# Transpositions by DMA in a graph stage, and two experts' results added by VectorE

## The edit

First stage: the hidden rows after SiLU are split into fp16 halves before they are transposed (ScalarE and VectorE read SBUF instead of PSUM), SyncE issues one DMA transposition of 128 x 1024 fp16 (256 KB) per tile from SBUF to SBUF, and the second product runs five tiles behind the hidden product instead of three. The hidden products have four PSUM banks instead of two; the adjacency's transpositions and the residual come one group earlier and later, and the loads of a group are issued between the transpositions. Last stage: VectorE adds the two weighted rows (128x128 fp32), after its subtraction for a later tile, and TensorE makes one product with the identity where it made two.

```diff
         A_XN = [a2.take(PER, D) for _ in range(2)]
+        A_TURNED = [a2.take(2 * CH, P, dt=F16) for _ in range(PER)]
         A_XH = [a2.take(PER, D, dt=F16) for _ in range(2)]
...
         A_H = [a2.take(HID) for _ in range(4)]
-        A_HH = [a2.take(CH, P, dt=F16) for _ in range(2)]
-        A_HL = [a2.take(CH, P, dt=F16) for _ in range(2)]
+        A_HALVES = [a2.take(2, HID, dt=F16) for _ in range(2)]
         A_JUNK = [a2.take(HID, dt=F16) for _ in range(2)]
...
         S_ROWB = a2.take(n_rows - ROWS_A)[0:2, :]
-        M_ROWB = a2.take(n_rows - ROWS_A, dt=F16)[0:2, :]
+        M_ROWB = late.take(n_rows - ROWS_A, dt=F16)[0:2, :]
         assert a2.at <= WORK_A
...
         D_WEIGHTED = [d.take(TOPK, 2, NODES) for _ in range(2)]
+        D_ADDED = [d.take(P) for _ in range(2)]
         D_NORM = [d.take(PER, D) for _ in range(2)]
...
         load = [sem("load_even"), sem("load_odd")]
+        turned = [sem(f"A_turned_{t}") for t in range(PER)]
         store = [sem("store_even"), sem("store_odd")]
...
             "h", "sq", "seps", "rs", "norm",
-            "silu", "hT", "hT_hi", "hT_lo",
+            "silu", "h_hi", "h_lo",
             "y", "x1")}
...
             "copied", "copied_half", "h", "hi", "lo",
-            "y", "yw", "sum",
+            "y", "yw", "added", "sum",
             "mv", "veps", "rstd", "nb", "norm",
...
-            over_groups(sp, a_load, 4, 0)
+            def a_turn(g, t):
+                n = g.tile(t)
+                sp.wait_ge(A["h_lo"], n + 1)
+                reached(sp, A["y"], n - 3)
+                sp.dma_start(A_TURNED[t], A_HALVES[t % 2].rearrange("p a b -> p (a b)"), transpose=True).then_inc(turned[t], 16)
+
+            def a_body(g):
+                for t in range(PER):
+                    g2, t2 = behind(g, t, 2)
+                    if g2.live():
+                        a_turn(g2, t2)
+                    if t == 1 and g.plus(3).live():
+                        a_load(g.plus(3))
+
+            for n in range(3):
+                a_load(Group(0, n))
+            for n in range(GROUPS + 1):
+                a_body(Group(0, n))
...
-                        nc.scalar.activation(A_JUNK[t % 2], PS[:, 2 + t % 2, :], ACT.Square, scale=UNSCALE * HID ** -0.5,
+                        nc.scalar.activation(A_JUNK[t % 2], PS[:, 2 + t, :], ACT.Square, scale=UNSCALE * HID ** -0.5,
                                              accum_out=A_SS[t % 2]).then_inc(A["sq"], 1)
-                    if t == 0 and g.plus(1).live():
-                        adj_hi(g.plus(1))
+                    if t == 3 and g.plus(2).live():
+                        adj_hi(g.plus(2))
                     g1, t1 = behind(g, t, 1)
...
                         n = g2.tile(t2)
-                        act.wait_ge(A["hT"], n + 1)
-                        reached(act, A["y"], n - 1)
-                        nc.scalar.activation(A_HH[t2 % 2], PS[:, 4 + t2 % 2, :].rearrange("p (a b) -> p a b", b=P), ACT.Copy).then_inc(A["hT_hi"], 1)
+                        act.wait_ge(A["silu"], n + 1)
+                        before, tb = behind(g2, t2, 2)
+                        reached(act, turned[tb], before.n * 16 + 16)
+                        nc.scalar.activation(A_HALVES[t2 % 2][:, 0], A_H[t2], ACT.Copy).then_inc(A["h_hi"], 1)
                     if t == 0 and g.plus(1).live():
...
             agg_hi(Group(0, 0))
+            adj_hi(Group(0, 1))
             over_groups(act, a_body, 2, 1)
...
                         dve.wait_ge(A["rs"], n + 1)
-                        reached(dve, A["hT"], n - 3)
-                        nc.vector.scalar_tensor_tensor(A_H[t1], PS[:, 2 + t1 % 2, :], A_RS[t1 % 2][:, 0:1], RMSW[:],
+                        reached(dve, A["h_lo"], n - 3)
+                        nc.vector.scalar_tensor_tensor(A_H[t1], PS[:, 2 + t1, :], A_RS[t1 % 2][:, 0:1], RMSW[:],
                                                        ALU.mult, ALU.mult).then_inc(A["norm"], 1)
...
                         a_agglo(up)
-                    if t == 1 and up.live():
+                    if t == 0 and up.live():
                         a_adjlo(up)
...
                         n = g2.tile(t2)
-                        dve.wait_ge(A["hT_hi"], n + 1)
-                        reached(dve, A["y"], n - 1)
-                        nc.vector.tensor_tensor(A_HL[t2 % 2], PS[:, 4 + t2 % 2, :].rearrange("p (a b) -> p a b", b=P), A_HH[t2 % 2], ALU.subtract).then_inc(A["hT_lo"], 1)
+                        dve.wait_ge(A["h_hi"], n + 1)
+                        nc.vector.tensor_tensor(A_HALVES[t2 % 2][:, 1], A_H[t2], A_HALVES[t2 % 2][:, 0], ALU.subtract).then_inc(A["h_lo"], 1)
                     if t == 1 and up.live():
                         a_deg(up)
-                    if t == 3 and g.plus(-1).live():
-                        a_out(g.plus(-1))
+                    if t == 1 and g.plus(-2).live():
+                        a_out(g.plus(-2))
                     if isinstance(g.n, int) and g.n == GROUPS and t == 0:
...
             a_agglo(g0)
-            over_groups(dve, a_body, 2, 1)
+            over_groups(dve, a_body, 2, 2)
...
                 dve.wait_ge(DD["y"], n + 1)
-                reached(dve, DD["sum"], n - 1)
+                reached(dve, DD["added"], n - 1)
                 w = WTOP[:, bass.ds(n, 1), :].rearrange("p a (b e) -> p (a b) e", e=TOPK).unsqueeze(3).broadcast_to([P, 2, TOPK, NODES])
...
                                         D_GH[t].rearrange("p a b c -> p (a b c)"), ALU.subtract).then_inc(DD["lo"], 1)
+
+            def d_add(g, t):
+                n = g.tile(t)
+                dve.wait_ge(DD["yw"], n + 1)
+                reached(dve, DD["sum"], n - 1)
+                first, second = (D_WEIGHTED[t % 2][:, e].rearrange("p b n -> p (b n)") for e in range(TOPK))
+                nc.vector.tensor_tensor(D_ADDED[t % 2], first, second, ALU.add).then_inc(DD["added"], 1)
...
                         d_lo(g, t)
+                    if g2.live():
+                        d_add(g2, t2)
                     if t == 3 and g.plus(-1).live():
...
                 for t in range(PER):
-                    g2, t2 = behind(g, t, 2)
-                    g3, t3 = behind(g, t, 3)
+                    g5, t5 = behind(g, t, 5)
                     if t == 2 and up.live():
...
                                 late_transposes()
-                        reached(pe, A["norm"], n - 1)
-                        dst = PS[:, 2 + t % 2, :]
+                        reached(pe, A["norm"], n - 3)
+                        dst = PS[:, 2 + t, :]
                         s = slice(t * P, (t + 1) * P)
...
                         product(dst, (A_GH[g.parity][:, s], A_GL[g.parity][:, s]), (GW1[0][:], GW1[1][:]), start=False).then_inc(A["h"], 1)
-                    if t == 0 and up.live():
-                        a_transpose(up)
-                    if g2.live():
-                        n = g2.tile(t2)
-                        pe.wait_ge(A["silu"], n + 1)
-                        reached(pe, A["hT_lo"], n - 1)
-                        for c in range(CH):
-                            last = nc.tensor.transpose(PS[:, 4 + t2 % 2, c * P:(c + 1) * P], A_H[t2][:, c * P:(c + 1) * P], IDENT[:])
-                        last.then_inc(A["hT"], 1)
-                    if g3.live():
-                        n = g3.tile(t3)
-                        pe.wait_ge(A["hT_lo"], n + 1)
-                        if t3 == 0:
-                            reached(pe, A["x1"], g3.n - 1)
-                        dst = PS[:, 6 + g3.parity, t3 * D:(t3 + 1) * D]
+                    if t == 3 and g.plus(2).live():
+                        a_transpose(g.plus(2))
+                    if g5.live():
+                        pe.wait_ge(turned[t5], g5.n * 16 + 16)
+                        if t5 == 0:
+                            reached(pe, A["x1"], g5.n - 1)
+                        dst = PS[:, 6 + g5.parity, t5 * D:(t5 + 1) * D]
                         nc.tensor.matmul(dst, ONE2[:], brow("gb2", 0, D), start=True, stop=False)
                         for c in range(CH):
-                            last = product(dst, (A_HH[t3 % 2][:, c], A_HL[t3 % 2][:, c]), (GW2[0][:, c], GW2[1][:, c]), start=False, stop=(c == CH - 1))
+                            last = product(dst, (A_TURNED[t5][:, c], A_TURNED[t5][:, CH + c]), (GW2[0][:, c], GW2[1][:, c]), start=False, stop=(c == CH - 1))
                         last.then_inc(A["y"], 1)
...
             a_aggregate(g0)
+            a_transpose(g0.plus(1))
             pe.wait_ge(prep_done, 3)
-            over_groups(pe, a_body, 2, 1)
+            over_groups(pe, a_body, 2, 2)
...
-            pe.wait_ge(A["hT_lo"], TILES)
+            pe.wait_ge(A["y"], TILES)
             b_transpose(g0)
...
                 n = g.tile(t)
-                pe.wait_ge(DD["yw"], n + 1)
+                pe.wait_ge(DD["added"], n + 1)
                 if t == 0:
...
```

(3 more changed lines are left out.)

## What the kernel has to compute

```python
x = x + gnn0(layernorm(x), adj)      # first stage: agg = eps*x + adj@x; h = agg@W1 + b1
                                     #   h = silu(rmsnorm(h) * w); out = h@W2 + b2   (hidden 512)
x = x + ffn0(layernorm(x))           # top-1 of 8 experts per token
x = x + gnn1(layernorm(x), adj)      # normalised adjacency
x = x + ffn1(layernorm(x))           # last stage: each graph has 2 of 8 experts
# ffn1: y_e = gelu(x@W1_e + b1_e)@W2_e + b2_e ; out = layernorm(x + w_1*y_1 + w_2*y_2)
```

## The kernel as it stood

| | before |
|---|---|
| median of three runs | 874.08 us |
| the profiled execution: own time, span | 874.57 us, 872.8 us |
| TensorE busy in the span | 727.8 us (83%) |
| VectorE, ScalarE, GpSimd busy | 569.3, 558.9, 382.4 us |
| first stage, 80 to 140 us: TensorE, VectorE, ScalarE busy | 57.83, 50.59, 45.22 us of 60 |
| last stage, 700 to 820 us: the same, and the DMA share | 113.27, 84.47, 88.24 us of 120; 0.75 |
| DMA share, 42 to 46 us and 46 to 50 us | 0.95 and 0.03 |
| granted TensorE clock in both stages | 1.00 |
| first SiLU of the first stage begins | 28.0 us |
| 256 KB copies WEXP to WORK between 700 and 840 us | 2.3 us from issue to landing |

### One profiled run, no edit

How to read it: one execution, slowest core, us unless ns; L and a number is a source line. 1 busy time by engine, 2 the same in 40 slices (tenths; PEclk the granted TensorE clock), 3 DMA queues, 4 the chain that set the end, 5 groups by cost and what they waited for, 6 DMA issues and landing times. The chain is left out here.

```text
span 872.8 us, 24394 instructions
## 1 busy us (share of the span) xinstructions
PE 727.8 (83%) x7911; PEld 506.4 (58%) x7911; DVE 569.3 (65%) x1894; ACT 558.9 (64%) x1156; POOL 382.4 (44%) x408
## 2 busy tenths in 40 slices
PE   2999999999589999559999953899985699999982
PEld 1566666666323333136666631677765598888882
DVE  4688888887625554555555525899975467777762
ACT  2677777777567777257777723577654467777771
POOL 4565665565205666700000018778710024444444
PEclk9999999999689999779999985555555699999997
DMA  3911110100000111236666731111100577777771
GB/s 90 235 40 36 36 30 24 36 18 2 24 1 26 40 37 40 76 119 222 229 237 231 269 113 44 39 34 34 38 1 0 214 257 279 274 270 264 268 264 37
DMA packets 99703, 98.86 MB, mean 113 GB/s; under 512 B 18444, under 2 KB 71604, under 8 KB 99640
## 3 DMA queue, kind: packets, MB, share of 16 engines
q1 hardware_dynamic: 94576, 88.89, 30.4%
q0 software_dynamic: 4096, 8.40, 3.1%
q10 hardware_dynamic: 968, 0.79, 0.3%
HBM read 20.71 MB, written 14.16 MB: 40 GB/s over the span
## 5 line engine op out<-in xcount | busy, mean ns | idle before, releaser
L564 POOL TENSOR_TENSOR WORK<-WORK,NEGH 128x4 f32<-128x4 f32 (+1 forms) x144 | 116.1, 810 | 207.7 <-DVE WORK L989 131.3
L638 POOL DMA_INDIRECT WORK<-rows_out,POS x64 | 63.6, 994 | 165.9 <-DMA rows_out<-XN 148.4
L1220 DVE TENSOR_TENSOR XN<-XN 128x512 f16<-128x512 f32 x72 | 49.9, 692 | 54.8 <-ACT XN L838 54.8
L1432 PE MATMUL PS<-WORK,XN 128*128 128x128 f16 (+1 forms) x544 | 80.2, 210 | 0.0
L1433 PE MATMUL PS<-WORK,XN 128*128 128x128 f16 (+1 forms) x544 | 79.6, 208 | 0.0
L1434 PE MATMUL PS<-WORK,XN 128*128 128x128 f16 (+1 forms) x544 | 79.4, 207 | 0.0
L742 ACT ACTIVATE WORK<-PS 128x512 f16<-128x512 f32 x64 | 38.2, 597 | 51.7 <-PE PS L1434 51.2
L776 ACT ACTIVATE WORK<-X,WORK 128x128 f32<-128x128 f32 x128 | 52.6, 489 | 29.0 <-DVE WORK L1005 29.0
L622 POOL DMA_INDIRECT rows_in<-XN,POS x64 | 62.4, 975 | 18.7 <-issue 17.7
L924 ACT ACTIVATE PS<-PS 128x512 f32<-128x512 f32 x64 | 37.6, 588 | 49.6 <-PE PS L1434 49.5
L835 ACT ACTIVATE XN<-PS,FB 128x512 f32<-128x512 f32 x72 | 48.8, 678 | 29.5 <-PE PS L1434 29.5
(11 more groups left out here) (306 smaller groups left out, 2636.8 us busy)
## 6 DMA issues: line engine op xcount, KB each, us to landing
WORK<-WEXP SPq DMA_DIRECT2D x72, 288.0 KB, 2.5
XN<-WEXP SPq DMA_DIRECT2D x64, 256.0 KB, 2.4
WORK<-WEXP SPq DMA_DIRECT2D x32, 256.0 KB, 2.4
XN<-rows_in SPq DMA_DIRECT2D x72, 64.0 KB, 1.8
rows_out<-XN SPq DMA_DIRECT2D x18, 256.0 KB, 2.9
X<-x SPq DMA_DIRECT2D x16, 256.0 KB, 2.7
WEXP<-WEXP SPq DMA_DIRECT2D x16, 256.0 KB, 2.3
SLOT<-WEXP SPq DMA_DIRECT2D x16, 256.0 KB, 2.3
```

The costliest lines, as they stand in the source:

```text
L564: nc.gpsimd.tensor_tensor(dst, src, NEGH[:, 0:k], ALU.pow).then_inc(s_out, 1)
L638: nc.gpsimd.indirect_dma_start(out=C_Y[g.parity][:, t], out_offset=None, in_=ROWS_OUT[:, :], in_offset=bass.IndirectOffsetOnAxis(ap=POS[:, ...
L1220: nc.vector.tensor_tensor(S_HL[q.parity][:, c], S_H[:, c], S_HH[q.parity][:, c], ALU.subtract).then_inc(S["h_lo"], 1)
L1432: nc.tensor.matmul(dst, lhs[0], rhs[0], start=start, stop=False)
```

## Timing with the edit

Slower: a run takes 2.3% more time than it did.

The changed kernel took 894.82 us, the median of four runs (887.15 to 900.21), beside 874.02 us before: a ratio of 1.0233, 95% interval 1.0154 to 1.0313. The profiled execution took 900.21 us, span 898.5 us, 25.7 us more than the span before.

The account below looks back on a forecast made before the run. It took TensorE to set the pace before, and VectorE to limit the changed first stage; 874 - 22 (first stage) + 8 (late start) - 16 (last stage) = 844 us, predicted as 845 us, between 818 and 905.

Parts of the forecast that it names:

- the gain of 22 us: First stage: transpositions leave TensorE, VectorE becomes the limit, a tile falls from 3.0 to 2.65 us; 0.35 us x 64.
- the waiting: First stage: some waiting on top of VectorE's 2.53 us a tile, giving an expected 2.65 us a tile.
- the late start: First stage: first transposition can't pass the expert weights on its queue; four tiles of work ahead hide part; 8 us charged.
- The named danger: First stage: a 256 KB transposition holds the queue much longer than a copy; at 3.6 us a tile, 38 us lost.
- that way's 904 us: Whole kernel: forecast end near 904 us if transpositions make first-stage tiles 3.6 us, with late start and last stage's gain.
- the gain of 16 us: Last stage: one of two fp32 products leaves TensorE, VectorE gets one addition; 0.25 us x 64 gained.
- The saving: Last stage: the fp32 product that leaves TensorE was to free 17.8 us for 46 tiles, 0.39 us a tile.

## Afterwards

### Why the prediction was wrong

The main cause: in both stages VectorE's queue, its work together with the waits and loads that stand in it in order, was so close behind TensorE that taking work from TensorE bought nothing, while the change added a late start in the first stage and work on VectorE in the last. The numbers that show it: 1.4 us less work for VectorE in a group of the changed first stage made the group 1.5 us shorter, and leaving out VectorE's loads of expert numbers made the changed last stage 9.1 us shorter. The kernel went from 874.02 to 894.82 us where 845 was forecast; the range of 818 to 905 held it, the direction was wrong.

**First stage, the gain of 22 us: the step that failed.** I let VectorE's busy time, 2.53 us a tile, plus a little waiting set the tile at 2.65 us, against 3.0 us on TensorE before. The tile took 3.2 us (12.9 us for four). I also read the rows of before a little wrong: a group took 12.5 us before, so 60 us held 19.2 tiles and not 20, a tile took 3.12 us, and VectorE was busy 2.63 us of it. The term that failed is the waiting: I put it at 0.12 us, and in the changed kernel VectorE was busy 2.63 us a tile and idle 0.6 us. VectorE works its queue in order; of its 11.0 us idle between 80 and 140 us the profile puts 6.5 to results of ScalarE and 4.1 to results of GpSimd. Before the change no such wait was for GpSimd. Two of GpSimd's operations of 128x512 took 1.48 and 1.46 us after the change and 1.28 and 1.16 before, and VectorE's low half now reads SBUF alone; no run put the PSUM input back, so the link isn't shown.

What is shown: with the transpositions left out altogether the group stayed at 12.75 us; with the low half of a tile cut to 64 of its 512 columns (379 ns instead of 732, 1.4 us a group), and the transpositions kept, it fell to 11.4 us. So TensorE at 96% busy before was not the only limit: VectorE's ordered queue stood at nearly the same time behind it. A timeline of the changed kernel shows one turn of it:

```profile
131.31 0.14 DVE L1070 TENSOR_SCALAR WORK<-WORK 128x1 f32<-128x1 f32 x1
...
131.53 2.48 POOL L583 TENSOR_TENSOR WORK<-WORK,NEGH 128x1 f32<-128x1 f32 x3 [2.16 <-DVE WORK L1070]
...
132.58 0.75 DVE L1064 SCALAR_TENSOR_TENSOR WORK<-PS,WORK,RMSW 128x512 f32<-128x512 f32 x1 [0.52 <-POOL WORK L583]
...
133.30 0.68 DVE L1051 TENSOR_TENSOR WORK<-PS,WORK 128x512 f16<-128x512 f32 x1
...
134.13 0.38 PE L1510 MATMUL PS<-BROW,ONE 2*128 2x512 f16 x1 [1.93 <-DVE WORK L1051]
```

VectorE waits for GpSimd's power (the factor of the normalisation), normalises, then makes the low half (L1051) without which the next group's first hidden product can't start; TensorE idles 1.93 us for it.

**First stage, the late start: right, and nearly in size.** I charged 8 us for a first transposition behind the weights on the same queue. Without transpositions the ninth hidden product started 12.1 us earlier; with 2 MB of the weights moved behind the first transpositions, the first second product came 6.4 us earlier and the kernel took 889.76 us. Against the kernel before, whose ninth hidden product started at 47.5 us, the start cost 8.8 us. By the rows two things made it: SyncE issued the first transposition at 38.9 us, behind loads that stood ahead of it in its order, though the first tile was ready at 29.9 us; and it landed 7.3 us after its issue instead of 3.1, behind the weights. Together with 5.8 us more for the steady groups this makes up nearly all of the first stage's loss of 14.9 us.

**The named danger, a transposition that holds the queue for 3.6 us a tile, did not come.** It took SyncE 1.23 us to issue and 3.1 us to land, and the steady group was nearly the same without it (12.75 us beside 12.9). The time came near that way's 904 us by another road, and that the range held it is luck.

**Last stage, the gain of 16 us: wrong in sign.** I let the product that leaves TensorE save 0.39 us a tile, and counted on 0.25 of it. The last stage grew from 165.8 to 179.0 us; with the old last stage put back alone it took 164.0 us and the kernel 884.25 us. Three things were wrong.

The saving was too large: in two kernels with the same group of 10.3 us, TensorE was busy 113.76 of 120 us with both products and 106.00 with one, 0.17 us a tile. The 0.39 us was the busy time of the product's rows, and the next product starts before they end.

VectorE was nearer its limit than its busy share of 70% said: loads of expert numbers by its sequencer count as no busy time, and the addition came on top. Leaving out those loads alone gave 169.9 us, moving the addition ahead of the other work alone 176.4 us, both together 166.6 us, 12.4 us under the changed stage. The loads were in the kernel before as well, and no run left them out there, so this shows what paces the changed stage and not how the 13.2 us lost divide.

And SyncE was full: neither in the kernel before nor in the changed one with the addition moved and VectorE's loads left out does SyncE record a wait between 700 and 840 us, and its fetches, loads and store fill a group of 10.5 us. Leaving out its loads took the kernel before from 165.8 to 160.1 us and the changed one from 166.6 to 159.6 us. There VectorE is 95% busy with one product, and TensorE 95% with two, though the kernel before still has VectorE's loads: past SyncE, the change moves the limit from one engine to another that is as full.

**What VectorE pays beyond its own work.** Part of that busy time isn't work. In the changed kernel without these loads, the addition took 1.25 us instead of 0.31 while GpSimd worked (548 ns on average between 720 and 840 us, with a median of 293):

```profile
776.85 1.27 POOL L685 TENSOR_TENSOR WORK<-WORK,GAMMA 128x512 f32<-128x512 f32 x1 [3.01 <-ACT WORK L928]
777.02 1.25 DVE L1416 TENSOR_TENSOR WORK<-WORK 128x128 f32<-128x128 f32 x1
...
779.58 0.31 DVE L1416 TENSOR_TENSOR WORK<-WORK 128x128 f32<-128x128 f32 x1
```

The Trainium skill, in "SBUF — State Buffer", section "Summary: rules for kernel authors", says of a VectorE operation with two SBUF inputs beside a GpSimd operation that reads SBUF: "the second one to issue **fully blocks** until the first finishes". The first two rows agree in that the addition, issued second, ends 0.15 us after GpSimd's operation; as it takes 0.3 us alone, they don't show that it stood still until then.

**The clock.** TensorE's granted clock was 0.89 between 80 and 140 us and 0.96 between 710 and 830 us, with stretches at the lower level of 1.2 GHz. Before, TensorE idled 2.2 of 60 and 6.7 of 120 us there and the clock was 1.00; after, it idled 8.8 of 60 and 22.6 of 120 us, at each group. In the last stage groups with such a stretch took 12.5 to 12.8 us and most others 10.8 to 11.4, yet a filler product on TensorE in each tile, which held the clock at 0.99, left the stage at 177.6 us: groups at full clock then took 11.3 to 11.5 us, so what the clock gave back, the filler took. In the first stage groups with a stretch took 13.3 us and others 12.3 to 12.9, so it is a part of the loss there, by these rows about 0.6 us in each of five groups.

**Open:** the 2.7 us that the unchanged stages between took less is within what single traces differ by: two kernels with the same code up to the last stage took 445.4 and 441.2 us there. Which of VectorE's waits in the first stage would shorten the group, if it went, no run shows.

### What to carry to other kernels

Before moving work off the busiest engine, add up for the next engine in line what its busy time leaves out: loads of registers, waits for a partner in the same tile, operations that stretch while GpSimd uses SBUF. If that sum comes near the tile's time, the gain can be nothing, as it was here, and an operation given to that engine can be paid in full; the test is to cut some of its work and see whether the tile shortens. Read the saving from how much of the engine's busy time goes, not from the busy time of one line, which overlaps the next. A small transfer that the pipeline waits for does not belong behind megabytes of weights in the same queue, nor behind their issue on the same engine.

### What the runs showed of the hardware that was not expected

- A DMA transposition of 128 x 1024 fp16 (256 KB) cost SyncE 1.23 us of issue and landed after 3.1 us. The DMA engines' share between 75 and 205 us was 0.53 with the transpositions and 0.10 without; over 130 us and 40 tiles that is, as an estimate, (0.53 - 0.10) x 130 / 40 = 1.4 us of all 16 engines each, about 188 GB/s. The Trainium skill, in "Advanced Engine Details and Errata", section "X-Bar Transpose (TRN2)", expects 350 to 400 GB/s; by this estimate the shape here reached about half of that.
- Loads of expert numbers show no busy row. Twelve of them keep SyncE from its next fetch for 2.1 us (store issued by 775.56 us, next fetch at 777.64 us; without them 0.1 to 0.5 us). VectorE's left 18.9 us of 140 idle ahead of the weighing with no releaser in the profile, and 1.9 us when they were gone. Without SyncE's the last stage of the kernel before fell from 165.8 to 160.1 us.
- VectorE's copy of 128 x 1024 fp16, 0.42 us in most tiles, took 1.50 us beside a GpSimd operation.
- TensorE's clock fell to its lower level for stretches in both changed stages, where it idled 8.8 of 60 and 22.6 of 120 us, at most 1.9 and 2.2 us at a time. With less work for VectorE, and the same products on TensorE, it idled 6.7 of 60 and 19.4 of 120 us, at most 1.2 and 0.9 us at a time, and kept 1.00.
